# GpSimd makes the edge codes and bias rows ahead of the sort, ScalarE the statistics of 34 of 50 node tiles

**Trace summary.** How to read it: one execution, slowest core, us unless ns; L and a number is a source line. 1 busy time by engine, 2 the same in 40 slices (tenths; PEclk the granted TensorE clock), 3 DMA queues, 4 the chain that set the end, 5 groups by cost and what they waited for, 6 DMA issues and landing times. The chain is left out here.

```text
span 2306.1 us, 27679 instructions
## 1 busy us (share of the span) xinstructions
PE 1454.6 (63%) x8420; PEld 1093.9 (47%) x8420; DVE 1270.9 (55%) x4043; ACT 677.9 (29%) x1884; POOL 1004.7 (44%) x1126
## 2 busy tenths in 40 slices
PE   5599995355745655655655656656646547465889
PEld 3477874234534434434434434434434435344667
DVE  8978783154644644644644545545545535445744
ACT  0243441042322322322322323323323323223310
POOL 1167676535445445445345345345344354453000
PEclk8799997577778877778878778778777777787999
DMA  8011213223223223223223222222232232221064
GB/s 178 29 47 48 62 50 90 71 58 88 70 70 87 69 69 86 69 73 84 68 73 83 68 76 80 68 77 79 65 83 77 62 87 68 69 77 55 14 193 153
DMA packets 112593, 177.17 MB, mean 77 GB/s; under 512 B 35998, under 2 KB 84509, under 8 KB 112445
## 3 DMA queue, kind: packets, MB, share of 16 engines
q0 software_dynamic: 43184, 109.96, 18.0%
q1 hardware_dynamic: 52847, 44.64, 7.5%
q10 hardware_dynamic: 16414, 20.81, 2.9%
HBM read 139.68 MB, written 35.65 MB: 76 GB/s over the span
## 5 line engine op out<-in xcount | busy, mean ns | idle before, releaser
L1134 POOL DMA_INDIRECT big<-node_table,rest x825 | 784.9, 951 | 239.9 <-issue 225.9
L1220 PE MATMUL psum<-big 128*125 128x257 f32 x1700 | 399.2, 388 | 39.4 <-DVE big L1757 39.1
L1220 PEld LDWEIGHTS psum<-big 128*125 128x125 f32 x1700 | 316.2, 191 | 93.9 <-DVE big L1757 46.1
L1575 DVE TENSOR_SCALAR rest<-psum,rest 128x125 f32<-128x125 f32 x100 | 30.1, 344 | 594.8 <-remote 554.1
L1239 PE MATMUL psum<-rest 65*125 65x512 bf16 x52 | 34.6, 666 | 488.6 <-ACT big L1376 488.6
L1132 POOL TENSOR_TENSOR rest<-rest 1x1 f32<-1x1 f32 x100 | 18.9, 189 | 693.7 <-PE psum L1220 668.0
L1370 ACT ACTIVATE rest<-big,rest 128x125 f32<-128x125 bf16 x850 | 268.9, 493 | 134.2 <-DVE rest L1705 134.2
L1239 PEld LDWEIGHTS psum<-rest 65*125 65x125 bf16 x52 | 9.2, 176 | 521.2 <-ACT big L1376 521.0
L1376 ACT COPY big<-psum 128x250 f32<-128x250 f32 x52 | 19.1, 367 | 687.1 <-remote 682.5
L1241 PE MATMUL psum<-rest,big 128*125 128x512 f32 x208 | 177.5, 1005 | 0.0
L1757 DVE TENSOR_SCALAR big<-big,rest 128x125 f32<-128x125 bf16 x850 | 169.0, 281 | 0.0
(11 more groups left out here) (430 smaller groups left out, 2786.7 us busy)
## 6 DMA issues: line engine op xcount, KB each, us to landing
big<-node_table,rest POOLq DMA_INDIRECT x825
slice_weights<-rest ACTq DMA_DIRECT2D x51, 252.0 KB
big<-slice_weights SPq DMA_DIRECT2D x50, 252.0 KB, 3.8
node_table<-big SPq DMA_DIRECT2D x50, 126.0 KB
normalised_turned<-big SPq DMA_DIRECT2D x50, 125.0 KB
rest<-normalised_turned SPq DMA_DIRECT2D x50, 125.0 KB
out_dram<-rest ACTq DMA_DIRECT2D x50, 125.0 KB
X<-in_x_dram SPq DMA_DIRECT2D x1, 5600.0 KB
```

What stands on the lines that cost most here:

```text
L1134: pool.indirect_dma_start(Gt[:, u, q * TW:(q + 1) * TW], None, table, bass.IndirectOffsetOnAxis(ap=item[:, u, 2 * q:2 * q + 1], axis=0)).t ...
L1220: mm = pe.matmul(bank[bAgg][0:R, 0:D + 1], P[:, u, q, :], Gt[:, at, q * TW:q * TW + D + 1], start=q == 0, stop=q == Q - 1)
```

**Timings so far.**

| what | us |
|---|---|
| time, median of 3 runs (lowest to highest) | 1620.71 (1609.23 to 1620.91) |
| span of the profiled execution | 2306.1 |
| edges landed, first VectorE work on them | 6.97 |
| VectorE's one-hot rows | 9.79 to 31.2 |
| VectorE's item halves | 69.07 to 71.14 |
| VectorE's bias rows | 72.83 to 78.34 |
| VectorE busy, 0 to 35 / 35 to 47 / 47 to 65 / 65 to 80 | 28.04 / 10.32 / 17.23 / 13.93 |
| DMA share of the same four stretches | 1.02 / 1.03 / 0.09 / 0.00 |
| GpSimd busy in the first 50 us, ScalarE busy in the first 50 us | 5.29, 1.29 |

**Computes.**

```python
xn = _layernorm(x, axis=-1)                       # x: 6250 x 256; src, dst: 100,000 edges, sorted by dst
x = x + gnn(xn, edge_index) + mix(xn[None])[0]
x = x + ffn(_layernorm(x)[None])[0]

# gnn: h = xn @ W.T + b;  a1 = h @ w_a1.T + b_a1;  a2 = h @ w_a2.T + b_a2
#      v = leaky_relu(a1[src] + a2[dst]); att = softmax of v over the edges of one src
#      out[src] = sum of att * h[dst]
# mix: linear attention of 8 heads, elu(q) + 1, elu(k) + 1
# ffn: softmax over 64 slices a head, attention among the slices, back to the nodes
```

**Patch.** GpSimd makes its masks first, then the edge codes in floating point (16 steps) and the bias rows (24 steps) instead of VectorE. x is loaded in five pieces of ten tiles, ahead of the clearing of the edge groups. ScalarE makes the mean and the sum of squares of tiles 0 to 33 with two accumulating passes each; VectorE keeps 16 tiles. The inverse deviation is an exponential of a logarithm followed by a correction step. VectorE's item halves move behind the first block's places, its first two `choose` ahead of the item flags.

```diff
+XC = 10
+ACT_TILES = 34
+WHOLE = 1.5 * 2.0 ** 23
...
+                    xv = x.rearrange("(t p) d -> p t d", p=R)
+                    for i in range(T // XC):
+                        ts = slice(XC * i, XC * (i + 1))
+                        for lo, hi in ((0, 112), (112, R)):
+                            sp.dma_start(X[lo:hi, ts, :], xv[lo:hi, ts, :]).then_inc(x_in[i], 16)
...
-                    xv = x.rearrange("(t p) d -> p t d", p=R)
-                    for lo, hi in ((0, 112), (112, R)):
-                        sp.dma_start(X[lo:hi], xv[lo:hi]).then_inc(x_in, 16)
...
-                    pool.wait_ge(coded, 3)
...
+                    n_code = [0]
+
+                    def code(ins):
+
+                        n_code[0] += 1
+                        ins.then_inc(coded, 1)
+                        pool.wait_ge(coded, n_code[0])
+
+                    def in_twos(ap):
+                        return ap.unsqueeze(2).to_broadcast([128, JW, 2])
+
+                    pool.wait_ge(edges_in, 64)
+                    dstf = dsti.bitcast(F32)
+                    code(pool.tensor_copy(dstf, dsti))
+                    code(pool.tensor_scalar(high, dstf, -1023.5, 1.0 / 2048, ALU.add, ALU.mult))
+                    code(pool.tensor_scalar(high, high, WHOLE, -WHOLE, ALU.add, ALU.add))
+                    code(pool.tensor_scalar(low, high, -2048.0, None, ALU.mult))
+                    code(pool.tensor_tensor(low, low, dstf, ALU.add))
+                    code(pool.tensor_copy(low2, in_twos(low)))
+                    pair, four = low, dstf
+                    code(pool.tensor_scalar(pair, srci, 0.5 - R, 0.5 / R, ALU.add, ALU.mult))
+                    code(pool.tensor_scalar(four, srci, 4.0, 4.0, ALU.mult, ALU.add))
+                    code(pool.tensor_scalar(pair, pair, WHOLE, -WHOLE, ALU.add, ALU.add))
+                    code(pool.tensor_tensor(four, four, high, ALU.add))
+                    code(pool.tensor_scalar(pair, pair, -8.0 * R, None, ALU.mult))
+                    code(pool.tensor_tensor(four, four, pair, ALU.add))
+                    code(pool.tensor_copy(high2, in_twos(four)))
+                    code(pool.memset(high2[:, JF + 1:JW, :], 0.0))
+                    code(pool.memset(high2[32:64, JF:JF + 1, :], 0.0))
+                    code(pool.memset(high2[64:128, JF:JF + 1, :], 0.0))
+
+                    assert n_code[0] == CODE_STEPS
+                    n_row = [0]
+
+                    def row_part_of(ins):
+
+                        n_row[0] += 1
+                        ins.then_inc(row_done, 1)
+                        pool.wait_ge(row_done, n_row[0])
+
+                    def three_parts(lo, hi):
+
+                        part, rest_of = row_part[:, lo:hi], brow[:, lo:hi]
+                        row_part_of(pool.tensor_copy(part, rest_of))
+                        row_part_of(pool.tensor_copy(row3[0:1, lo:hi], rest_of[0:1]))
+                        row_part_of(pool.tensor_tensor(rest_of, rest_of, part, ALU.subtract))
+                        row_part_of(pool.tensor_copy(part, rest_of))
+                        row_part_of(pool.tensor_copy(row3[32:33, lo:hi], rest_of[32:33]))
+                        row_part_of(pool.tensor_tensor(row3[64:65, lo:hi], rest_of[64:65], part[64:65], ALU.subtract))
+
+                    row_part_of(pool.memset(brow[:, D:D + 1], 1.0))
+                    row_part_of(pool.memset(ones3, 1.0))
+                    row_part_of(pool.memset(row3, 0.0))
+                    row_part_of(pool.memset(WT[:, :, D], 0.0))
+                    pool.wait_ge(weights_in, 16 * 12)
+                    row_part_of(pool.tensor_scalar(bq1, bq, 1.0, None, ALU.add))
+                    three_parts(0, D + 1)
+                    three_parts(BK_AT, ROW_W)
...
+                    pool.wait_ge(va_done, 1)
+                    row_part_of(pool.tensor_tensor(brow[:, D + 1:D + 3], prepared[0:65], ba[0:65], ALU.add))
+                    three_parts(D + 1, D + 3)
+                    assert n_row[0] == ROW_STEPS
...
+                    act.preload_act_table_set("natural_log_exp_and_others")
+
+                    def tile_mean(t):
+
+                        if t % XC == 0:
+                            act.wait_ge(x_in[t // XC], 32)
+                        if t >= 2:
+                            act.wait_ge(act_stats, 2 * t - 1)
+                        act.activation(unread[:, t % 2, :], X[:, t, :], ACT.Identity, scale=-1.0 / D,
+                                       accum_out=neg_mean[:, t:t + 1]).then_inc(act_stats, 1)
+
+                    def tile_squares(t):
+
+                        act.wait_ge(act_stats, max(2 * t, 1))
+                        act.activation(unread[:, t % 2, :], X[:, t, :], ACT.Square, bias=neg_mean[:, t:t + 1],
+                                       accum_out=squares[:, t:t + 1]).then_inc(act_stats, 1)
+
+                    tile_mean(0)
+                    for t in range(ACT_TILES):
+                        if t + 1 < ACT_TILES:
+                            tile_mean(t + 1)
+                        tile_squares(t)
...
+                    act.copy(prepared, bank[7][:, 8:10]).then_inc(va_done, 1)
+                    act.copy(WT[:, :, D + 1:D + 3], bank[7][:, 0:2 * DC].rearrange("p (c w) -> p c w", c=DC)
+                             ).then_inc(va_done, 1)
+                    act.wait_ge(prep_psum, 3)
                     act.copy(WT[:, :, 0:D], bank[0].rearrange("p (c n) -> p c n", c=DC)).then_inc(WT_done, 1)
                     act.wait_ge(stats_done, 1)
-                    act.activation(rstd, var, ACT.Sqrt).then_inc(std_done, 1)
-                    act.preload_act_table_set("natural_log_exp_and_others")
+                    act.activation(rstd, var, ACT.Ln).then_inc(std_done, 1)
+                    act.wait_ge(std_done, 1)
+                    act.activation(rstd, rstd, ACT.Exp, scale=-0.5).then_inc(std_done, 1)
...
                     dve.tensor_copy(key_iota, iota_i).then_inc(rk, 1)
+                    dve.tensor_copy(iota_r, iota_i).then_inc(rk, 1)
+                    dve.tensor_copy(group_id, group_id_i).then_inc(rk, 1)
+                    dve.tensor_copy(ident16s, ident).then_inc(rk, 1)
+                    dve.scalar_tensor_tensor(before16, ident, OWN, before, ALU.mult, ALU.add).then_inc(rk, 1)
+                    n[0] += 5
+                    dve.wait_ge(rk, n[0])
+                    step(dve.tensor_tensor(pick2, ident16s[:, 0:HALF_S], ident16s[:, HALF_S:2 * HALF_S], ALU.add))
                     dve.wait_ge(edges_in, 64)
-                    n[0] += 1
                     step(dve.tensor_copy(srcf, srci))
                     step(dve.tensor_scalar(tile_i, srcf, 1.0 / R, 0.5 / R - 0.5, ALU.mult, ALU.add))
-                    step(dve.tensor_copy(tile_f, tile_i))
-                    step(dve.tensor_copy(tile2, tile_f.unsqueeze(2).to_broadcast([128, JW, 2])))
+                    step(dve.tensor_copy(tile2, tile_i.unsqueeze(2).to_broadcast([128, JW, 2])))
                     for k in range(NB):
                         js = slice(BW * k, BW * (k + 1))
                         dve.tensor_tensor(twos(hot[:, js, :]), pairs(tile2[:, js, :], BW, T), names(BW, T),
                                           ALU.is_equal).then_inc(hot_done, 1)
-                    dve.tensor_copy(iota_r, iota_i).then_inc(rk, 1)
-                    dve.tensor_copy(group_id, group_id_i).then_inc(rk, 1)
-                    dve.tensor_copy(ident16s, ident).then_inc(rk, 1)
-                    dve.scalar_tensor_tensor(before16, ident, OWN, before, ALU.mult, ALU.add).then_inc(rk, 1)
-                    dve.tensor_scalar(low, dsti, 2047, None, ALU.bitwise_and).then_inc(rk, 1)
-                    dve.tensor_scalar(high, dsti, 11, None, ALU.logical_shift_right).then_inc(rk, 1)
-                    n[0] += 6
-                    dve.wait_ge(rk, n[0] - 2)
-                    dve.tensor_tensor(pick2, ident16s[:, 0:HALF_S], ident16s[:, HALF_S:2 * HALF_S], ALU.add).then_inc(rk, 1)
-                    n[0] += 1
-                    step(dve.tensor_scalar(tile_i, srcf, 0.5 / R, 0.25 / R - 0.5, ALU.mult, ALU.add))
-                    step(dve.scalar_tensor_tensor(srcf, tile_i, -2.0 * R, srcf, ALU.mult, ALU.add))
-                    step(dve.tensor_scalar(srcf, srcf, 4.0, 4.0, ALU.mult, ALU.add))
-                    dve.tensor_copy(low2, low.unsqueeze(2).to_broadcast([128, JW, 2])).then_inc(rk, 1)
-                    n[0] += 1
-                    step(dve.tensor_tensor(high2, srcf.unsqueeze(2).to_broadcast([128, JW, 2]),
-                                           high.unsqueeze(2).to_broadcast([128, JW, 2]), ALU.add))
-                    dve.memset(high2[:, JF + 1:JW, :], 0.0).then_inc(coded, 1)
-                    dve.memset(high2[32:64, JF:JF + 1, :], 0.0).then_inc(coded, 1)
-                    dve.memset(high2[64:128, JF:JF + 1, :], 0.0).then_inc(coded, 1)
-                    dve.wait_ge(coded, 3)
-
-                    dve.wait_ge(counted, 1)
```

(145 more changed lines are left out.)

**Forecast.** VectorE was taken to bound the kernel until the first normalised tile. Moving 26 us off it was to save 23 to 25 us there, less 1 for the item halves: 24 less, 1597 us, range 1584 to 1613.

**Effect.** The kernel now needs 1.0% less time.

| kernel | median us | lowest to highest | runs |
|---|---|---|---|
| before | 1613.40 | 1602.21 to 1620.91 | 10 |
| changed | 1598.88 | 1588.36 to 1628.51 | 10 |

The ratio is 0.9899, with a 95% interval of 0.9869 to 0.9930: faster by 1.0%, which is 11 to 21 us. On another chip the same kernel gave 0.9885 (0.9843 to 0.9927). The first profile after fell into an execution with a granted clock of 0.919 and 1626.7 us, and the one shown ahead of the prediction took 2306.1 us, so the profiles compared here are of a second run of each kernel: 1606.7 us before (clock 0.934) and 1596.2 us after (clock 0.939). Up to 80 us VectorE's rows in both profiles of the kernel before agree within 0.1 us.

The account below looks back on a forecast made before the run.

Parts of the forecast that it names:

- the statistics on ScalarE: Head of the kernel: 34 of the 50 node statistics leave VectorE for ScalarE, taking 11.2 us off VectorE.
- ScalarE's end: Head: ScalarE's 68 statistics passes of 125x256, at 0.605 us each from 12 us on, end at 53 us.
- the work moved to GpSimd: Head: GpSimd makes edge codes and bias rows instead of VectorE, done near 42 us if VectorE doesn't hold it up.
- 7 us of codes: Head: edge codes leave VectorE, with a few constants made while the edges are in flight, together about 7 us.
- 5.5 us of bias rows: Head: bias rows leave VectorE, 5.5 us of the time between 72.83 and 80.05 us.
- the only condition: Head: GpSimd finishes codes and rows near 42 us provided VectorE doesn't hold it up.
- the rival: Head: GpSimd columns beside VectorE's fp16 passes cost 3.9 ns or double, VectorE's passes stretch; about 1630 us, chance of slower 0.07.
- The first normalised tile: End of VectorE's chain in the head: the tile starts near 56 to 57 us, saving 23 to 25 us.
- 22 us of codes: Head: GpSimd's some 11,800 columns, at 1.3 ns per cast column and 3.9 per tensor_tensor column, take 22 us.
- the way to the other side: Head: GpSimd's codes and rows end at 65 to 110 us, first unit waits; about 1630 us, chance of slower 0.07.

**Why the prediction was right, and which of its steps failed.**

The forecast was 24 us less, 1597 us; the medians moved by 14.5 us, from 1613.4 to 1598.9, and the ratio of 0.9899 stands for 11 to 21. The direction, and VectorE's chain as the place where the gain is made, were right. The size of that gain was not. That the changed kernel came out within 2 us of the forecast is luck in part: 1597 was worked out from 1620.7, the median of three runs, where ten gave 1613.4; and of the 14.5 us only 10.2 are the head's (the work ahead of the first block of the sort, up to VectorE's first 128x1792 pass), on which the forecast rests.

**The main cause of the outcome is the statistics on ScalarE.** With VectorE making those of 48 of the 50 tiles again, and all else as changed, the head was 10.7 us longer and the time 0.9991 of the kernel before (0.9952 to 1.0029). The term was forecast as 11.2 us for 34 tiles and measured as 10.7 for 32. ScalarE's end was forecast well enough too, by two errors that nearly cancel, a start at 16.3 us instead of 12 and a shorter tile: it costs 1.03 us (two passes of 0.42 and 0.49 us with a read of the accumulator of 0.19 behind each), and the 34 tiles end near 51 us where 53 was forecast.

**The term that failed is the work moved to GpSimd.** I took 7 us of codes and 5.5 us of bias rows off VectorE at no price to it; the only condition was that VectorE doesn't hold up GpSimd, and the reverse stood in the rival alone. But VectorE's 14 one-hot passes rose from 21.47 to 32.20 us. Its other passes near them grew by some 5 us: six 112x50 passes from 1.56 to 3.29, the first cast from 0.57 to 1.21. VectorE reached the statistics at 62.5 us instead of the 44.7 that the forecast implies (51.7 before, less 7). The first normalised tile came at 72.5 instead of 56 to 57 us. With the codes made by VectorE again it had 6.8 us more to do and the head ended 6.6 us earlier, at 0.9817 of the kernel before; with codes and bias rows both on VectorE it ended 5.3 us earlier. So GpSimd's part, as the change has it, was a loss.

**GpSimd's own work was mis-sized for the same reason.** 22 us of codes were forecast from its prices alone. They took 35 us beside the one-hot passes and 24 when started behind them. The 24 are near the forecast by cancelling errors: tensor_tensor passes of 784 columns took 1.9 us where 3.1 were reckoned, and four tensor_scalar passes 2.2 to 3.0 us where the price of a cast gives 1.0.

**The mechanism is an exclusion between passes, and it has conditions.** Where GpSimd's passes were memsets, which read nothing, eight one-hot passes (two inputs) beside them took 1.61 us each as if alone, while VectorE's one-input cast grew from 0.57 to 1.77 us. Where GpSimd's passes read, ten of the 14 one-hot passes were held, once each, by 0.64 to 1.65 us, and these delays are the 10.7 us. The Trainium skill, page "SBUF — State Buffer", section "SBUF: two separate sides", has a rule for this: the second port pair of VectorE is GpSimd's only one, and it is an exclusive lock which the pass that starts first keeps for its whole instruction; a VectorE pass with two inputs in SBUF contends only with a GpSimd pass that reads SBUF, one in a two-port mode with any. The conditions agree with these runs, for the casts only if they ran in such a mode, which no view here shows. "For its whole instruction" does not agree on each point: beside a GpSimd tensor_scalar pass of 2.85 us VectorE lost some 0.5 us and then ran five two-input passes of 0.21 us each, though spans on GpSimd are rough.

I had the case as the way to the other side (about 1630 us) and priced it too high, since I let GpSimd's passes delay the first unit directly, while in the trace its rows end at 68 us, in time for the first unit.

**What stays open** is a part of the time behind the head. The head accounts for 10.2 us of the change, just below the interval of the ratio (11 to 21 us). With x in one piece the time was 12 us below the kernel before in two comparisons, with a head only 1.4 to 2 us shorter; with a delay of 2.3 us on top it was still 7.6 us below, with a head 0.9 us longer. What goes with this surplus is the granted clock of the output phase. The kernel before has 17 us at 1.2 GHz there (clock 0.58 over 20 us), the changed one none, and from the last gather to the end it takes 182.2 us before and 175.1 after. Six variants without the stretch (seven comparisons) were 4 to 13 us further below the kernel before than their heads account for. Of three with it, one was 2 and one 7 us further below, and one was 7 us less far. On average the two groups are some 9 us apart, near what the stretch costs, but the interval of each ratio reaches 4 to 8 us to either side and each comparison has one profile: that the stretch explains the surplus is likely and not shown. What brings it is open: a head as late as that of the kernel before did not. Nor does it explain the run with 38 tiles on ScalarE instead of 34: its ratio was 0.9928 against 0.9840, some 14 us more, with the head unmoved and the stretch in both. Differences of some 10 us between variants of this kernel can't be put down to the head alone.

The best variants had the codes on VectorE, with the bias rows on GpSimd at once (1584.4 us) or after the group table (1589.5 us), 0.9817 and 0.9840 of the kernel before; the two can't be told apart.

**What to carry to other kernels.**

Before work goes from VectorE to GpSimd, look at what VectorE runs beside it: a GpSimd pass that reads SBUF and a VectorE pass with two SBUF inputs hold each other up, so the codes on GpSimd, beside 21 us of one-hot passes, cost VectorE 11 us there to save it 6.3 of its own work. ScalarE took over 34 tiles of statistics at three times VectorE's price and held up nobody. Split the load that such work waits for, too: here five pieces of x instead of one were worth 8 us of the head.

**What the runs showed of the hardware that was not expected.**

- A GpSimd pass of 128x2 elements, 0.23 us elsewhere, lasted 11.07 us, from the middle of VectorE's back-to-back two-input passes until past their end. With memsets ahead of it the same pass lasted 9.73 us, again past the last of them. Where a GpSimd pass that reads was running when they began, both took turns (one-hot pass 1.60 to 3.26 us, median 2.24, against 1.61). Spans on GpSimd are rough, but its next pass did not start until 32.93 us either.
- GpSimd memsets left VectorE's two-input passes alone and tripled a one-input cast (0.57 to 1.77 us).
- A GpSimd tensor_scalar pass of 2.85 us held VectorE's two-input passes for some 0.5 us only; its tensor_tensor passes and casts held them to their end.
- Putting x in one piece delayed ScalarE's first statistics from 16 to 42 us.
- The output phase ran at 2.4 GHz throughout, or had 17 us at 1.2 GHz (clock 0.58 over the 20 us around it), in different variants of one kernel whose last phase is the same: with it 180.1 to 182.6 us passed from the last gather to the end, without it 168.1 to 176.1.
